# Feed-forward and first mixing inputs formed by ScalarE and GpSimd instead of VectorE, with a new table for the list scheduler

### What is the reference?

```python
xa = _ln(x, ln1_w, ln1_b)
sx = shift(xa) - xa                      # the token before, minus this one
xxx = xa + sx * maa_x                    # first mixing input
m = einsum(tanh(xxx @ maa_w1), maa_w2)   # five mixings w, k, v, r, g
xk = xa + sx * (maa_k + mk)              # and so for w, v, r, g
...                                      # projections k, v, r, g, the scan over the tokens, group norm
x = x + y * g @ Wo.T
xc = _ln(x, ln2_w, ln2_b)
sxc = shift(xc) - xc
xk2 = xc + sxc * fmaa_k                  # feed-forward inputs
xr2 = xc + sxc * fmaa_r
rr = sigmoid(xr2 @ fWr.T)
kk = square(relu(xk2 @ fWk.T))
x = x + rr * (kk @ fWv.T)
```

### Which lines change?

The first mixing input (`r_xxx`) and the two feed-forward inputs (`r_ffn`) were one VectorE instruction per channel tile. Now ScalarE writes sx times the vector into the destination, and GpSimd adds xa to it in place. There are 16 such tiles of the first and 32 of the second over the kernel. The next normalisation's GpSimd subtraction into sx now waits for the scaling of the last feed-forward input as well. The table `URGENT` has other numbers, and some other kinds of pieces, so that the whole stage is put in another order.

```diff
-        xxx = chain([work("DVE", 0.9, "r_xxx", *at, ct, after=[sx[ct], *own_done[-1:]]) for ct in range(CT)])
+        xxx = chain([work("ACT", 0.6, "r_xxx_scaled", *at, ct, after=[sx[ct], *own_done[-1:]]) for ct in range(CT)])
+        xxx = chain([work("POOL", 1.06, "r_xxx", *at, ct, after=[xxx[ct]]) for ct in range(CT)])
...
-        fk = chain([work("DVE", 0.9, "r_ffn", *at, "fk", ct, after=[sx[ct]]) for ct in range(CT)])
-        fr = chain([work("DVE", 0.9, "r_ffn", *at, "fr", ct, after=[sx[ct], fk[-1]]) for ct in range(CT)])
+        fk = chain([work("ACT", 0.6, "r_ffn_scaled", *at, "fk", ct, after=[sx[ct]]) for ct in range(CT)])
+        fr = chain([work("ACT", 0.6, "r_ffn_scaled", *at, "fr", ct, after=[sx[ct], fk[-1]]) for ct in range(CT)])
+        fk = chain([work("POOL", 1.06, "r_ffn", *at, "fk", ct, after=[fk[ct]]) for ct in range(CT)])
+        fr = chain([work("POOL", 1.06, "r_ffn", *at, "fr", ct, after=[fr[ct], fk[-1]]) for ct in range(CT)])
...
-URGENT = {"r_gather": -1.9, "w_hi": -16.9, "plain_weights": 2.2, "r_dec": 6.5, "r_normed": -0.3, "r_sq": -3.2,
-          "r_inv": 3.7, "r_hidden": -0.5, "r_mean": -0.2, "r_spread": 3.0, "r_start": -2.6, "r_mix": 0.3,
-          "r_wide": 0.5, "r_gn": -1.1, "r_centred": -2.3, "r_centre": 3.0}
+URGENT = {"r_mix": 0.4, "r_dev": 3.9, "r_dec": -2.6, "w_lo_first": 5.6, "r_std": 1.8, "r_stdy": 3.7,
+          "r_own_value": -4.3, "r_sq": 2.9, "r_y": -1.9, "r_mean": -0.6, "r_start": 2.3, "r_gn": -1.7,
+          "r_gate": 1.4, "r_tanh": 2.4, "r_hidden": -1.3, "w_hi": -1.7, "r_ffn_scaled": -5.7, "r_var": 1.9,
+          "w_load": -0.2, "r_wide": -2.3}
...
# ScalarE
+            def r_xxx_scaled(layer, hf, ct):
...
+                e.activation(tmp_b[:, ct, :], sx[:, ct, :], ACT.Copy, scale=V(layer, "maa_x", ct)).then_inc(*XXX_SCALED.mark(layer, hf, ct))
+            def r_ffn_scaled(layer, hf, name, ct):
...
+                e.activation(dst[:, ct, :], sx[:, ct, :], ACT.Copy,
+                             scale=V(layer, "fmaa_" + name[1], ct)).then_inc(*FFN_SCALED.mark(layer, hf, name, ct))
...
# VectorE
-                e.scalar_tensor_tensor(seq(tmp_b[:, ct, :]), seq(sx[:, ct, :]), V(layer, "maa_x", ct), xa_now[:, ct, :, :],
-                                       ALU.mult, ALU.add).then_inc(*XXX.mark(layer, hf, ct))
...
-                e.scalar_tensor_tensor(seq(dst[:, ct, :]), seq(sx[:, ct, :]), V(layer, "fmaa_" + name[1], ct),
-                                       xa_now[:, ct, :, :], ALU.mult, ALU.add).then_inc(*FFN.mark(layer, hf, name, ct))
...
# GpSimd
-                if n and NORM_ORDER[n - 1][0] == "ln1":
-                    q.wait_ge(*MIXED.at(*NORM_ORDER[n - 1][1:], "g", CT - 1))
+                if n:
+                    kind, *at = NORM_ORDER[n - 1]
+                    q.wait_ge(*(MIXED.at(*at, "g", CT - 1) if kind == "ln1" else FFN_SCALED.at(*at, "fr", CT - 1)))
...
+            def r_xxx(layer, hf, ct):
+                dst = seq(tmp_b[:, ct, :])
+                q.wait_ge(*XXX_SCALED.at(layer, hf, ct))
+                e.tensor_tensor(dst, dst, xa_now[:, ct, :, :], ALU.add).then_inc(*XXX.mark(layer, hf, ct))
+            def r_ffn(layer, hf, name, ct):
+                dst = seq((ks[hf] if name == "fk" else rs[hf])[:, ct, :])
+                q.wait_ge(*FFN_SCALED.at(layer, hf, name, ct))
+                e.tensor_tensor(dst, dst, xa_now[:, ct, :, :], ALU.add).then_inc(*FFN.mark(layer, hf, name, ct))
```

More of the change, by code:

```diff
@@ L704, in build @@
         BONUS = event("bonus_ready")
+        XXX_SCALED, FFN_SCALED = event("mix_input_scaled"), event("ffn_input_scaled")
         TANH, EXPD, DECAY = event("tanh"), event("decay_exp"), event("decay_ready")
@@ L716, in build @@
         CEN, INV, NORMED = event("centred"), event("inverse_std"), event("normalised")
-        XXX, MIXED = event("mix_input"), event("mixed")
+        MIXED = event("mixed")
         ZERO = event("decay_zeroed")
@@ L720, in build @@
         GATED = event("y_scaled")
-        FFN, KK = event("ffn_input"), event("kk_scaled")
+        KK = event("kk_scaled")
         KV_LO, PT_LO, MAX3, NEG3, INV3, PROB3 = event("tile_lo"), event("probs_lo"), event("max"), event("neg_max"), event("inverse"), event("prob")
@@ L729, in build @@
         GATE = event("y_gated")
+        XXX, FFN = event("mix_input"), event("ffn_input")
         SX, OWN, X_SET_P = event("shifted"), event("own"), event("x_updated_last")
@@ L1474, in tmp_a_free @@
                     q.wait_ge(*OWNP.at(*HALVES[n - 1], CT - 1))
+            def r_xxx_scaled(layer, hf, ct):
+                n = HALVES.index((layer, hf))
+                if n:
+                    q.wait_ge(*PROD.at(("R", *HALVES[n - 1], "g"), CT - 1))
+                q.wait_ge(*SX.at(("ln1", layer, hf), ct))
+                e.activation(tmp_b[:, ct, :], sx[:, ct, :], ACT.Copy, scale=V(layer, "maa_x", ct)).then_inc(*XXX_SCALED.mark(layer, hf, ct))
+            def r_ffn_scaled(layer, hf, name, ct):
+                dst = ks[hf] if name == "fk" else rs[hf]
+                q.wait_ge(*SX.at(("ln2", layer, hf), ct))
+                e.activation(dst[:, ct, :], sx[:, ct, :], ACT.Copy,
+                             scale=V(layer, "fmaa_" + name[1], ct)).then_inc(*FFN_SCALED.mark(layer, hf, name, ct))
             def r_bonus(layer, ct):
@@ L1615, in scalar @@
             does = {f.__name__: f for f in (weights, linear, linear_by_input, score0, turn0, norm_a, norm_m, norm_b, norm_c, barrier, r_sq, r_std,
-                                            r_state, r_aff, r_hi, r_take, r_bonus, r_tanh, r_tanh2, r_decay, r_start, r_centred, r_stdy, r_gn,
+                                            r_state, r_aff, r_hi, r_take, r_xxx_scaled, r_ffn_scaled, r_bonus, r_tanh, r_tanh2, r_decay, r_start, r_centred, r_stdy, r_gn,
                                             split_ctx, ctx_next, bias_rows, bias_slots, value, key, score, turn, weigh)}
@@ L1818, in r_add @@
                 e.tensor_tensor(xh, xh, ps[:, bank, 0:HN], ALU.add).then_inc(*X_SET_D.mark(tag, co))
-            def r_ffn(layer, hf, name, ct):
-                dst = ks[hf] if name == "fk" else rs[hf]
-                q.wait_ge(*SX.at(("ln2", layer, hf), ct))
-                e.scalar_tensor_tensor(seq(dst[:, ct, :]), seq(sx[:, ct, :]), V(layer, "fmaa_" + name[1], ct),
-                                       xa_now[:, ct, :, :], ALU.mult, ALU.add).then_inc(*FFN.mark(layer, hf, name, ct))
             def r_fv(tag, co, bank):
@@ L1896, in vector @@
             does = {f.__name__: f for f in (weights, linear, linear_by_input, score0, weigh0, norm_a, norm_b, norm_c, barrier, r_cen, r_inv, r_normed,
-                                            r_lo, r_xxx, r_mixed, r_vlo, r_own_v, r_kv, r_scan, r_y, r_invy, r_gated, r_add,
-                                            r_ffn, r_fv, split_ctx, ctx_next, bias_rows, bias_slots, value, key, score, turn, weigh)}
+                                            r_lo, r_mixed, r_vlo, r_own_v, r_kv, r_scan, r_y, r_invy, r_gated, r_add,
+                                            r_fv, split_ctx, ctx_next, bias_rows, bias_slots, value, key, score, turn, weigh)}
             q.wait_ge(*FIRST.at("ones"))
@@ L1955, in barrier @@
                 barrier_waits(q, place)
-            does = {f.__name__: f for f in (weights, r_mixx, r_shift, r_own_value, r_fv_add, r_recv, r_gate, barrier)}
+            does = {f.__name__: f for f in (weights, r_mixx, r_xxx, r_ffn, r_shift, r_own_value, r_fv_add, r_recv, r_gate, barrier)}
             q.wait_ge(*FIRST.at("ones"))
```

### Where does the old version spend its time?

One profiled execution on the slowest core, in us unless ns is written; L12 is line 12 of the kernel. 1 busy time (PEld: TensorE's weight loads), 2 busy tenths in 40 slices (PEclk: granted clock), 3 DMA queues, 4 the chain that ended last, 5 costly groups with the idle time before them and its releaser, 6 DMA issues.

```text
span 3197.8 us, 37048 instructions
## 1 busy us (share of the span) xinstructions
PE 2939.4 (92%) x14360; PEld 2256.8 (71%) x14360; DVE 1755.1 (55%) x3424; ACT 1219.2 (38%) x2717; POOL 771.6 (24%) x372
## 2 busy tenths in 40 slices
PE   8988998999987999999899998888999999999979
PEld 4533443443443888888788887778888878888868
DVE  1148868497883446546446446445446455546444
ACT  1132332322232345434445344445345444445343
POOL 0026546266652011121111120121111111111101
PEclk9988898998998999999999998899999999999979
DMA  4310110020121011011011011220111010111011
GB/s 187 150 65 27 36 55 27 28 78 14 53 79 53 14 40 40 27 40 40 27 40 40 27 40 40 89 80 27 40 40 33 35 40 27 40 40 40 27 40 65
DMA packets 29629, 154.63 MB, mean 48 GB/s; under 512 B 5312, under 2 KB 10432, under 8 KB 13968
## 3 DMA queue, kind: packets, MB, share of 16 engines
q1 hardware_dynamic: 29456, 152.27, 13.6%
HBM read 150.29 MB, written 1.84 MB: 48 GB/s over the span
## 4 chain that ended last, share of the span: by engine, by line
PE 74%; DVE 13%; ACT 8%; issue 3%; DMA 2%; POOL 1%; SPq 0%; ACTq 0%; DVEq 0%; POOLq 0%
PE ps L1011 13%; PE ps L1105 13%; PE ps L1218 5%; PE ps L1220 5%; PE ps L1219 5%; PE ps L1237 4%; PE ps L1235 4%; PE ps L1236 4%; PE ps L1272 3%; PE ps L1024 3%; ACT w_hi L1314 3%; DVE scratch L1878 2%; PE ps L1259 2%; PE ps L1145 2%; PE ps L1185 2%
## 5 line engine op out<-in xcount | busy, mean ns | idle before, releaser
L922 POOL TENSOR_TENSOR w_lo<-raw,w_hi 128x2048 fp32r<-128x2048 f32 (+1 forms) x80 | 332.2, 4153 | 1826.8 <-ACT w_hi L1314 1826.8
L1235 PE MATMUL ps<-ctx_hi,w_hi 128*128 128x376 f32 x1024 | 349.8, 342 | 3.3 <-DVE q_lo L1650 2.6
L1236 PE MATMUL ps<-ctx_lo,w_hi 128*128 128x376 f32 x1024 | 345.6, 338 | 0.0
L1237 PE MATMUL ps<-ctx_hi,w_lo 128*128 128x376 f32 x1024 | 345.3, 337 | 0.0
L1218 PE MATMUL ps<-w_hi,ctx_hi 128*128 128x512 f32 (+1 forms) x768 | 308.5, 402 | 9.3 <-DVE ctx_lo L922 5.5
L1945 POOL TENSOR_TENSOR buf<-buf,r 128x896 f32<-128x896 f32 x128 | 270.5, 2115 | 179.5 <-DVE buf L1793 152.3
L1219 PE MATMUL ps<-w_lo,ctx_hi 128*128 128x512 f32 (+1 forms) x768 | 304.5, 396 | 0.0
L1220 PE MATMUL ps<-w_hi,ctx_lo 128*128 128x512 f32 (+1 forms) x768 | 303.7, 395 | 0.0
L1590 ACT ACTIVATE scratch<-ps,soft 112x376 f32<-112x376 f32 x256 | 147.3, 575 | 405.7 <-DVE soft L1874 405.7
L1272 PE MATMUL ps<-pt,v_hi 128*128 128x224 f32 (+1 forms) x768 | 222.1, 323 | 63.6 <-DVE pt L922 63.6
L1793 DVE TENSOR_TENSOR_SCAN buf<-w,ps 128x448 f32<-128x448 f32 x256 | 268.9, 1073 | 9.3 <-PE ps L1185 4.0
(11 more groups left out here) (233 smaller groups left out, 6165.5 us busy)
## 6 DMA issues: line engine op xcount, KB each, us to landing
raw<-weights SPq DMA_DIRECT2D x80, 1024.0 KB, 4.8
plain<-weights SPq DMA_DIRECT2D x40, 1024.0 KB, 4.8
row_raw<-ctxT SPq DMA_DIRECT2D x16, 188.0 KB, 2.4
r<-ctxT SPq DMA_DIRECT2D x3, 752.0 KB, 8.0
k<-ctxT SPq DMA_DIRECT2D x3, 752.0 KB, 10.7
w<-ctxT SPq DMA_DIRECT2D x3, 752.0 KB, 13.0
v<-ctxT SPq DMA_DIRECT2D x3, 752.0 KB, 15.7
x<-xT SPq DMA_DIRECT2D x2, 896.0 KB, 13.8
```

Of the source, the lines that this page charges most:

```text
L922: return e.tensor_tensor(dst, src, hi.bitcast(F32), ALU.subtract)
L1235: e.matmul(ps[:, bank, 0:SP], hi, ctx_pair[0][:, bb, ct, :], start=ct == 0, stop=False)
L1236: e.matmul(ps[:, bank, 0:SP], hi, ctx_pair[1][:, bb, ct, :], start=False, stop=False)
L1237: m = e.matmul(ps[:, bank, 0:SP], lo, ctx_pair[0][:, bb, ct, :], start=False, stop=ct == CT - 1)
```

### How long did it take before?

| | |
|---|---|
| median of 3 runs | 3198.83 us (3195.99 to 3200.23) |
| profiled execution, its own time | 3199.71 us |
| its span in the profile | 3197.8 us |
| mean granted TensorE clock | 0.953 |
| busy, whole span: PE, DVE, ACT, POOL | 2939.4, 1755.1, 1219.2, 771.6 us |
| chain that ended last: PE, DVE, ACT, POOL | 74%, 13%, 8%, 1% |
| busy in 240 to 1040 us: PE, DVE, ACT, POOL | 718.60, 589.46, 236.48, 430.19 us |
| busy in 480 to 560 us: PE, DVE, ACT, POOL | 68.59, 69.45, 20.89, 54.34 us, granted clock 0.87 |
| busy in 960 to 1040 us: PE, DVE, ACT, POOL | 59.92, 24.81, 23.12, 22.75 us, granted clock 0.84 |

### What happened to the run time?

Change in run time: -0.50%.

The kernel after takes 3183.27 us (3182.25 to 3183.92), against 3199.53 us before in the same session. The ratio is 0.9950, with a 95% interval of 0.9933 to 0.9968. The profiled execution took 3182.25 us and its span is 3180.4 us.

The account below looks back on a forecast made before the run. The recurrent stage is bound by TensorE, with gaps where VectorE's queue or a serial chain of small steps comes last. 20 + 10 - 16, about 14 us gained, gives 3185 us, range 3160 to 3208 us.

Parts of the forecast that it names:

- the two ways in which it let the relief of VectorE pay: Recurrent stage: some 20 us off the chain, and 10 us from scans and TensorE's mixings coming sooner in scan phases.
- Two terms of the sum: Recurrent stage: a gain of 20 + 10 us from relieving VectorE, and a cost of 8 to 16 us from GpSimd's additions.
- VectorE is a second bound of the scan phases, and loses 50 to 55 us: From 480 to 560 us VectorE is as busy as TensorE (69.45 against 68.59 us); removing 48 instructions frees 50 to 55 us.
- The long fused instructions are held up by GpSimd beside them: VectorE's 48 fused instructions cost 650 ns at best, up to 4910 ns where GpSimd works on SBUF beside them.
- ScalarE gains 28 us: In the recurrent stage ScalarE takes on 48 scalings of about 0.57 us, 28 us in all.
- 30 us for the relief (20 on the chain, 10 through earlier scans): Recurrent stage: 20 of VectorE's 55 us lie on the chain; sooner scans and mixings are allowed 10 us more.
- 8 to 16 us for the additions, as latency at the end of each normalisation: Some 4 us on each of eight norms for scaling and four GpSimd additions, perhaps half exposed: 8 to 16 us lost.
- both have room: From 240 to 1040 us GpSimd and ScalarE are busy only 430.19 and 236.48 of 800 us, so can take the work.
- its way to the other side, at 3212 us: Additions queue behind scan multiplications, scalings behind evictions, TensorE's clock drops: 3212 us; chance of slower by over 0.2% 0.22.
- The four fused instructions before the last feed-forward, 8.73 us on the chain: At the last normalisation of the recurrence, four VectorE instructions taking 8.73 us, counted in the 20 us on the chain.

### Why was the prediction right, and which step of it failed?

The prediction was 3185 us, the measurement 3183.27 us. The direction and the time were right. The mechanism was right in part: of the two ways in which it let the relief of VectorE pay, the earlier scans are seen in the traces and the shorter path to the inputs is not. Two terms of the sum were mis-sized in opposite directions, and one condition of the gain was left out. That the sum still came within 2 us is luck.

In what follows, the old order is the order of all instructions in the kernel before, and the new order that of the kernel after. Scans are VectorE's, scan multiplications GpSimd's. The inputs are the 48 tiles of feed-forward and first mixing inputs that the change touches. TensorE's waits are those of its matmuls and of its weight loads added up, which compares kernels but is not time lost, as both can stand in one stall.

**The main cause.** VectorE's queue is emptied of some 55 us of work, so the scans, which share that queue, reach TensorE sooner. Between the kernels before and after, TensorE's waits for scans fell from 62.5 to 43.2 us. This pays only in an order in which GpSimd's 48 additions don't hold up its scan multiplications. In the new order the engines are worth 20.4 us: 3203.68 us with the fused instruction on VectorE, 3183.27 us with the work on ScalarE and GpSimd. In the old order the same move costs 9 us (3207.43 against 3198.25 us).

**VectorE is a second bound of the scan phases, and loses 50 to 55 us: right.** Its busy time fell from 1755.1 to 1700.7 us. When 48 instructions of the old form that read a constant and that nobody waited for were added to VectorE in the kernel after, it took 3214.33 us, 31 us more, and TensorE's waits for scans rose from 43.2 to 84.4 us. So time on VectorE's queue is enough to lose the gain, without any step of the path from shifted rows to inputs on it. The added work was 62.6 us, more than the 55 us taken away, and it slowed GpSimd's additions beside it as well, so the 31 us are not the price of the queue alone.

**The long fused instructions are held up by GpSimd beside them: right.** In the kernel before, the 10 that overlapped no GpSimd instruction ran 652 to 675 ns, the other 38 up to 4910 ns. The added ones, which depended on nothing, also ran from 600 to 4802 ns, eight of them taking 12.94 us at the last normalisation, where GpSimd's split of a weight block ran beside them and took 4.75 us. ScalarE's scalings stay within 651 to 671 ns. The Trainium skill, "SBUF — State Buffer", section "Who interferes with whom", says that a VectorE instruction with two SBUF inputs contends with a GpSimd instruction that reads SBUF, and that ScalarE never waits on another engine; the traces agree on both, with these numbers.

**ScalarE gains 28 us: a little low.** The 0.57 us of one scaling came from an instruction of another kind. The scalings took 0.65 to 0.67 us each, 31.4 us in all.

**30 us for the relief (20 on the chain, 10 through earlier scans): too high where it could be measured alone, and with the weight on the wrong part.** With the additions left out, in the old order, the move gains 18.6 us (3178.05 against 3196.68 us in that session). There TensorE's waits for scans fell from 62.5 to 44.0 us, and its matmuls' waits for the inputs from 18.3 to 12.2 us. In the kernel after, with the additions, the latter are 21.3 us: the path to the inputs is not shorter at all.

**8 to 16 us for the additions, as latency at the end of each normalisation, since "both have room": this is the step that failed.** In the old order the additions cost 29.4 us (3207.43 against 3178.05 us). Leaving them out took 7.2 us off the matmuls' waits for the inputs, which is about the latency that was priced, and 22.3 us off TensorE's waits for scan multiplications, which was not in the sum. The room was real on average, 430.19 of 800 us busy. But GpSimd works its list in order, so an addition whose scaling is late holds every scan multiplication behind it: at one feed-forward GpSimd idled 4.34 us for a scaling that stood behind an eviction on ScalarE, and over the stage TensorE's waits for multiplications went from 37.2 us in the kernel before to 64.0 us. The prediction named this queue as its way to the other side, at 3212 us. In the old order that is nearly what happened.

**The order was not priced.** The sum took the move as if it would fall into a schedule that suits it. The kernel after with the old scheduler table takes 3194.15 us, no difference from before that can be told, and the kernel before with the new table 3217.91 us, 20 us slower. The new order with the engines of before gives 3203.68 us, 5 us slower. No one part carries the gain; the pair does. In the new order TensorE's waits for multiplications are the same with the additions and with the fused instruction (25.0 and 25.7 us). With the two terms as they were measured in the old order the sum would be 18.6 - 29.4, some 11 us slower. It is the new order, which stood in no term, that made the forecast of 14 us faster come near the 16 us measured.

**The four fused instructions before the last feed-forward, 8.73 us on the chain, would be won: wrong.** That stretch got longer, from 9.9 to 13.2 us between the first subtraction and the first product, since the new order puts a 4.51 us weight split into GpSimd's list between them. Before, the same kind of split ran beside the fused instructions and stretched one to 4910 ns. In the old order the move did shorten it, to 7.9 us.

What stays open is why the new table, given the move, is 11 us better than the old one, though TensorE's waits for scans and multiplications sum to about the same (68.2 and 69.4 us). Open too is what the additions still cost in the new order. No kernel left them out there; the traces show only that TensorE's matmuls waited 21.3 us for the inputs with them and 16.6 us with the fused instruction.

### What carries over to other kernels?

An instruction moved to an engine that is half idle is not free: if that engine works a fixed list, look at what stands behind the moved piece and whether its input is surely there. Price the relief and the new queue apart, for instance by one kernel that leaves the new work out and one that gives the old work back without its dependence. A forecast that comes out near can still rest on two wrong terms: here the relief alone was worth 18.6 us and not 30, and the additions cost 29.4 us and not 16. A schedule and the engines it was drawn for are to be measured as a pair: here the new engines in the old order were 9 us slower than the kernel before, the old engines in the new order 5 us slower, and both together 16 us faster.

### What did the runs show of the hardware?

A VectorE instruction of two SBUF inputs that has nothing to wait for but its predecessor ran 0.60 to 4.80 us for the same 440 columns. The time went with what GpSimd did beside it: in the four kernels that have such instructions, the 42 that overlapped no GpSimd instruction all ran 646 to 686 ns. GpSimd paid too: additions into k of 1058 ns averaged 1322 ns beside them, and its subtractions averaged 1065 ns in the kernel before and 934 ns once the fused instructions were gone. The scans on VectorE, with one input in SBUF and one in PSUM, averaged 1.07 us in all kernels.

And 10.7 of the 17.4 us between the spans appear as TensorE busy time: the same 14360 matmuls ran at a mean granted clock of 0.957 instead of 0.953, while TensorE's idle time fell from 258.4 to 251.7 us. Fewer waits did not always go with a higher clock: with the new engines in the old order TensorE's matmuls waited 85.5 us for other engines in the recurrent stage, against 88.6 us in the kernel before, and the clock was 0.952.
